# A selective-scan kernel: dt of the first direction kept in SBUF, another order of the first units, one slot fewer for B rows

### What is the reference?

```python
xs = jnp.stack([x0, x1, x0[..., ::-1], x1[..., ::-1]], axis=1)
x_dbl = jnp.einsum('bkdl,kcd->bkcl', xs, x_proj_w)
dts, Bs, Cs = jnp.split(x_dbl, [r, r + n], axis=2)
dts = jnp.einsum('bkrl,kdr->bkdl', dts, dt_projs_w)
dts = jax.nn.softplus(dts + dt_projs_b[None, :, :, None])
As = -jnp.exp(A_logs).reshape(K, d, n)

def step(hs, inp):
    xt, dt, Bt, Ct = inp
    dA = jnp.exp(dt[..., None] * As)
    hs = hs * dA + (dt * xt)[..., None] * Bt[:, :, None, :]
    y = jnp.einsum('bkdn,bkn->bkd', hs, Ct)
    return (hs, y)
...
ys = ys + xs * Ds.reshape(K, d)[None, :, :, None]
y0 = ys[:, 0] + ys[:, 2, :, ::-1]
y1 = ys[:, 1] + ys[:, 3, :, ::-1]
```

### Which lines change?

The `arena` in SBUF grows from five to six tiles of 4096 columns. The dt tiles (0, 0) and (0, 1) (orientation, third) are kept in its fifth and sixth part and no longer stored; stage 2 loads its dt rows from there, SBUF to SBUF, where they lie in these two. The other four are made first, as far as their places are free, and are stored as before. In stage 2 VectorE makes the first dt x and the first u, in two halves, with a semaphore of its own; D is built after units 1 and 2 of a quad, not 0 and 1. The ring of B rows has five slots, not six; `yout` has one buffer, not two, so `take_y` of tile X waits for the store of tile X-1; `yprev` moves into the arena. The order of the transfers in SyncE's loop is not changed.

```diff
--- before.py
+++ after.py
@@ -73,8 +73,8 @@
         "mask": sb("mask", [128, TB]),
         "d_diag": sb("d_diag", [DW, 2, DB, DW]),
         "Aneg": sb("Aneg", [128, NK * DB * NG * NP]),
-        "arena": sb("arena", [128, 5 * L]),
-        "late_stored": [sem(f"dt_late_stored_{n}") for n in range(6)],
+        "arena": sb("arena", [128, 6 * L]),
+        "late_stored": [sem(f"dt_late_stored_{n}") for n in range(4)],
     }
 
 
@@ -86,11 +86,12 @@
     SR = SEG // W
     CR = CH // W
     BATCH = 4 * CH
-    GROUPS = 2 * ZQ * 2
+    DT_ORDER = ((0, 2), (1, 0), (0, 1), (1, 1), (1, 2), (0, 0))
+    GROUPS = 2 * len(DT_ORDER)
     ctx = ExitStack()
     with ctx:
         sb, ps, sem = memory(nc, ctx)
-        early = sb("p1_early", [128, L + CT * PAD * PAD])
+        padded = sb("p1_padded", [HALF, CT, PAD, PAD])
         w_in = sb("p1_w_in", [C, CT, HALF])
         w_in_raw = sb("p1_w_in_raw", [C, CT, HALF])
         w_z_raw = sb("p1_w_z_raw", [C, CT, HALF])
@@ -121,14 +122,9 @@
         pmix = ps("p1_pmix", [128, 4, CH])
 
 
-
-        x = early[0:C, 0:L]
-        padded = early[0:HALF, L:].rearrange("p (t h w) -> p t h w", t=CT, h=PAD)
+        x = keep["arena"][0:C, 4 * L:5 * L]
         by_cols = keep["arena"][0:HALF, L:3 * L].rearrange("p (t l) -> p t l", t=CT)
-        HL = L // 2
-        dt_halves = [[early[:, 0:HL], keep["arena"][:, 4 * L:4 * L + HL]], [early[:, HL:L], keep["arena"][:, 4 * L + HL:5 * L]]]
-        dt_tiles = [None, None, keep["arena"][:, 3 * L:4 * L],
-                    keep["arena"][:, 0:L], keep["arena"][:, L:2 * L], keep["arena"][:, 2 * L:3 * L]]
+        dt_tiles = [keep["arena"][:, n * L:(n + 1) * L] for n in (4, 5, 3, 0, 1, 2)]
 
         w_loaded = sem("p1_w_loaded")
         x_loaded = [sem(f"p1_x_loaded_{e}") for e in range(NSEG)]
@@ -177,10 +173,7 @@
 
         def group(n):
 
-
-            if n < 4:
-                return 0, n % 2, n // 2
-            return n // (2 * ZQ), n // 2 % ZQ, n % 2
+            return *DT_ORDER[n // 2], n % 2
 
         def slot(n):
 
@@ -212,13 +205,9 @@
             sp.wait_ge(rows_out, 2 * NCH)
             sp.dma_start(rows[0, :, (NSEG - 1) * SEG:], xd[0:DTS, (NSEG - 1) * SEG:]).then_inc(stored, 16)
             sp.dma_start(rows[1, :, :], xd[DTS:2 * DTS, :]).then_inc(stored, 16)
-            for n in range(2):
-                _, q, b = group(n)
-                sp.wait_ge(dt_done, n + 1)
-                sp.dma_start(dts[0, q * 128:(q + 1) * 128, b * BATCH:(b + 1) * BATCH], dt_halves[q][b]).then_inc(stored, 16)
             sp.wait_ge(late_loaded, 16 * LATE)
             sp.wait_ge(cols_stored, 16 * CT)
-            sp.wait_ge(stored, 16 * (UNITS + NSEG + 1 + 2))
+            sp.wait_ge(stored, 16 * (UNITS + NSEG + 1))
 
         @block.gpsimd
         def _(pool):
@@ -330,27 +319,21 @@
                 if o and q == 1 and b == 0:
                     act.wait_ge(cols_stored, 16 * CT)
                 whole = dt_tiles[o * ZQ + q]
-                if whole is None:
-                    place, source = dt_halves[q][b], slot(n)
-                elif o:
+                if o:
                     place = whole.rearrange("p (w h) -> p w h", h=H)[:, :, b * H // 2:(b + 1) * H // 2]
                     source = slot(n).rearrange("p (h w) -> p w h", w=W)
                 else:
                     place, source = whole[:, b * BATCH:(b + 1) * BATCH], slot(n)
                 nc.scalar.activation(place, source, ACT.Softplus, bias=bdt[:, o, q:q + 1]).then_inc(dt_done, 1)
 
-            def store_pair(n):
-
-                o, q, _ = group(n)
-                act.wait_ge(dt_done, n + 2)
+            def store_dt(n):
+
+                o, q, b = group(n)
+                if b == 0 or (o == 0 and q < 2):
+                    return
+                act.wait_ge(dt_done, n + 1)
                 nc.scalar.dma_start(dts[o, q * 128:(q + 1) * 128, :], dt_tiles[o * ZQ + q]
-                                    ).then_inc(keep["late_stored"][n // 2 - 2], 16)
-
-            def store_half(n):
-                _, q, b = group(n)
-                act.wait_ge(dt_done, n + 1)
-                nc.scalar.dma_start(dts[0, q * 128:(q + 1) * 128, b * BATCH:(b + 1) * BATCH], dt_halves[q][b]
-                                    ).then_inc(keep["late_stored"][n + 2], 16)
+                                    ).then_inc(keep["late_stored"][o * ZQ + q - 2], 16)
 
             act.wait_ge(pad_zeroed, 2)
             act.wait_ge(bias_done, 1)
@@ -370,11 +353,8 @@
             take_low(1)
             for n in range(GROUPS):
                 take_dt(n)
-                if n % 2 == 0 and n > 4:
-                    store_pair(n - 2)
-            store_pair(GROUPS - 2)
-            for n in range(2, 4):
-                store_half(n)
+                if n:
+                    store_dt(n - 1)
 
         @block.tensor
         def _(pe):
@@ -440,7 +420,6 @@
                     pe.wait_ge(silu_done, UNITS)
                 if n == 1:
                     pe.wait_ge(rows_out, 2 * NCH)
-                    pe.wait_ge(dtr_done, 2)
                 need(pe, dt_done, n - 1)
                 pe.wait_ge(dtr_done, b + 1)
                 for c in range(4):
@@ -489,7 +468,7 @@
     UP = 3
     HQ = 3
     DT_RING = 3
-    REP_RING = 6
+    REP_RING = 5
     HT_RING = 4
     PARTS = 4
     PT = NTB // PARTS
@@ -525,8 +504,8 @@
         hT = sb("hT", [128, HT_RING, CH])
         D = keep["arena"][:, HQ * NP * SEG:4 * L].rearrange("p (g b n t) -> p g b n t", g=NG, b=NTB, n=NI)
         state = sb("state", [128, SQ * NP])
-        yout = sb("yout", [128, 2, CH])
-        yprev = sb("yprev", [128, 2, CH])
+        yout = sb("yout", [128, CH])
+        yprev = keep["arena"][:, 4 * L:4 * L + 2 * CH].rearrange("p (n t) -> p n t", n=2)
         dA = ps("dA", [128, 2, SEG])
         pT = ps("pT", [128, 2, CH])
         ybank = ps("ybank", [128, CH])
@@ -539,6 +518,7 @@
         yprev_loaded = [sem("yprev_loaded_even"), sem("yprev_loaded_odd")]
         y_stored = [sem("y_stored_even"), sem("y_stored_odd")]
         dtx_done = [sem(f"dtx_done_{n}") for n in range(DB)]
+        first_u = sem("first_u")
         u_done = sem("u_done")
         exp_done = sem("exp_done")
         scan_done = sem("scan_done")
@@ -552,6 +532,10 @@
         y_out = sem("y_out")
         block = ctx.enter_context(nc.Block())
 
+        def u_count(P):
+
+            return P
+
         def rep_slot(step, j):
             return (step * 4 + j) % REP_RING
 
@@ -565,16 +549,17 @@
                 if X >= DT_RING:
                     sp.wait_ge(exp_done, (X - DT_RING + 1) * NG * NP)
                     sp.wait_ge(dtx_done[(X - DT_RING) % DB], (X - DT_RING) // DB + 1)
-                if X == 2 * DB:
-                    for late in keep["late_stored"][4:]:
-                        sp.wait_ge(late, 16)
                 if X == NSEG * DB:
-                    for late in keep["late_stored"][:4]:
+                    for late in keep["late_stored"]:
                         sp.wait_ge(late, 16)
                 first = direction(step) // 2 * DI + db * DW
+                if direction(step) % 2 == 0 and first < 2 * 128:
+                    column = (4 + first // 128) * L + segment(step) * SEG
+                    source = keep["arena"][first % 128:first % 128 + DW, column:column + SEG]
+                else:
+                    source = dts[direction(step) % 2, first:first + DW, tokens(step)]
                 for ni in range(NI):
-                    sp.dma_start(dt2[ni * DW:(ni + 1) * DW, X % DT_RING, :], dts[direction(step) % 2, first:first + DW, tokens(step)]
-                                 ).then_inc(dt_loaded[X % DT_RING], 16)
+                    sp.dma_start(dt2[ni * DW:(ni + 1) * DW, X % DT_RING, :], source).then_inc(dt_loaded[X % DT_RING], 16)
 
             def load_x(X):
                 step, db = divmod(X, DB)
@@ -589,7 +574,7 @@
                 n = step * 4 + j
                 if n >= REP_RING:
                     old_step, old_j = divmod(n - REP_RING, 4)
-                    sp.wait_ge(u_done, (old_step * DB + DB - 1) * 4 + old_j + 1)
+                    sp.wait_ge(u_done, u_count((old_step * DB + DB - 1) * 4 + old_j))
                 for m in range(2):
                     for ni in range(NI):
                         row = (k // 2) * 2 * NSTATE + (2 * j + m) * NI + ni
@@ -616,7 +601,7 @@
             def store_y(X):
                 sp.wait_ge(y_out, X + 1)
                 for m in range(4):
-                    sp.dma_start(y_place(X)[m], yout[m * TB:(m + 1) * TB, X % 2, :].rearrange("p (b d) -> p b d", d=DW)
+                    sp.dma_start(y_place(X)[m], yout[m * TB:(m + 1) * TB, :].rearrange("p (b d) -> p b d", d=DW)
                                  ).then_inc(y_stored[X % 2], 16)
 
             def load_yprev(X):
@@ -664,14 +649,15 @@
             def make_dtx(X):
                 pool.wait_ge(dt_loaded[X % DT_RING], 32 * (X // DT_RING + 1))
```

(38 more changed lines are left out.)

### What does the profiler show before the change?

The page is one execution under the profiler, slowest core; times in us unless marked ns, Lnnn a source line. Parts: engine busy times, 40 slices in busy tenths (PEclk is TensorE's granted clock), DMA queues, the critical chain, the costliest instruction groups (busy, mean ns, idle before and its releaser), DMA issues. The chain is left out here.

```text
span 1409.0 us, 40931 instructions; the slowest of 8 cores (1388.3 to 1409.0 us)
## 1 busy us (share of the span) xinstructions
PE 1019.8 (72%) x17694; PEld 771.5 (55%) x17694; DVE 1162.7 (83%) x1009; ACT 954.4 (68%) x1375; POOL 1022.1 (73%) x356
## 2 busy tenths in 40 slices
PE   5983038777868878787978587887858887665675
PEld 2330037666757767576766466666646666423464
DVE  3970069999998989898999999999999999325677
ACT  2456038777967878696979688888968888532124
POOL 0000169989989999999999899999989999024204
PEclk9997559989988999898999899999998999865766
DMA  2139876546646484848476565758557570490001
GB/s 69 45 85 328 229 171 141 137 97 141 139 99 146 95 172 92 169 99 158 109 162 157 110 153 136 182 126 180 132 128 138 124 153 20 88 170 0 1 1 45
DMA packets 140698, 173.51 MB, mean 123 GB/s; under 512 B 98694, under 2 KB 108646, under 8 KB 139238
## 3 DMA queue, kind: packets, MB, share of 16 engines
q1 hardware_dynamic: 139654, 160.41, 51.6%
q10 hardware_dynamic: 864, 10.49, 2.3%
HBM read 135.71 MB, written 35.13 MB: 121 GB/s over the span
## 5 line engine op out<-in xcount | busy, mean ns | idle before, releaser
L679 POOL TENSOR_TENSOR u<-dtx,reps 128x2048 f32<-128x2048 f32 x192 | 878.6, 4593 | 54.9 <-DVE arena L734 44.7
L734 DVE TENSOR_TENSOR_SCAN arena<-dA,state,u 128x1024 f32<-128x1024 f32 x288 | 652.9, 2328 | 7.2 <-ACT dA L761 6.9
L812 PE MATMUL pT<-ident,arena 128*128 128x128 f32 x3072 | 490.3, 307 | 127.0 <-DVE arena L734 64.9
L761 ACT ACTIVATE dA<-dt,Aneg 128x1024 f32<-128x1024 f32 x384 | 433.1, 1128 | 155.5 <-DVE arena L734 129.3
L812 PEld LDWEIGHTS pT<-ident,arena 128*128 128x128 f32 x3072 | 411.8, 198 | 195.2 <-ACT hT L767 85.9
L767 ACT ACTIVATE hT<-pT 128x512 f32<-128x512 f32 x768 | 421.2, 599 | 83.9 <-PE pT L812 81.7
L825 PE MATMUL ybank<-hT,arena 128*32 128x64 f32 x12288 | 286.0, 232 | 147.5 <-ACT hT L767 106.9
L825 PEld LDWEIGHTS ybank<-hT,arena 128*32 128x32 f32 x12288 | 208.6, 115 | 214.5 <-ACT hT L767 140.2
L734 DVE TENSOR_TENSOR_SCAN arena<-dA,u 128x1024 f32<-128x1024 f32 x96 | 212.8, 2270 | 50.0 <-POOL u L679 47.6
L668 POOL TENSOR_TENSOR dtx<-dt,x 128x1024 f32<-128x1024 f32 x32 | 76.3, 2385 | 171.6 <-DMA x<-xs 171.6
L716 DVE TENSOR_TENSOR arena<-pmask,ccol 128x512 f32<-128x512 f32 x128 | 81.1, 675 | 22.9 <-PE ybank L825 22.8
(11 more groups left out here) (138 smaller groups left out, 623.1 us busy)
## 6 DMA issues: line engine op xcount, KB each, us to landing
reps<-rows SPq DMA_DIRECT2D x256, 256.0 KB, 6.7
dt<-dts SPq DMA_DIRECT2D x96, 256.0 KB, 5.1
x<-xs SPq DMA_DIRECT2D x96, 256.0 KB, 5.4
ytok<-yout SPq DMA_DIRECT2D x192, 64.0 KB, 3.6
dts<-arena ACTq DMA_DIRECT2D x4, 2048.0 KB, 26.5
yprev<-ytok SPq DMA_DIRECT2D x96, 64.0 KB, 3.7
xs<-p_by_rows SPq DMA_DIRECT2D x8, 384.0 KB, 3.0
xs<-arena SPq DMA_DIRECT2D x2, 1536.0 KB, 13.0
```

What stands on the lines that cost most here:

```text
L679: nc.gpsimd.tensor_tensor(u[:, P % UP, :, :], dtx2[:, X % 2, :].unsqueeze(1).broadcast_to([128, 2, SEG]), reps[:, rep_slot(step, j), :, :] ...
L734: nc.vector.tensor_tensor_scan(h[:, G % HQ, np, turn], dA[:, U % 2, turn], u[:, U // 2 % UP, U % 2, turn], state[:, col:col + 1] if step % ...
L761: nc.scalar.activation(dA[:, U % 2, :], dt2[:, X % DT_RING, :], ACT.Exp, scale=keep["Aneg"][:, col:col + 1]).then_inc(exp_done, 1)
L812: last = nc.tensor.transpose(pT[:, n % 2, m * 128:(m + 1) * 128], quad[:, 4 * b + m:NP * SEG:TB], keep["ident"][:, :])
```

### How long did it take before?

| what | value |
|---|---|
| time, median of 3 runs | 1408.44 us (1407.76 to 1415.92) |
| the profiled execution | 1410.82 us, span of its slowest core 1409.0 us |
| spans of the 8 cores | 1388.3 to 1409.0 us |
| VectorE busy | 1162.7 us (83%) |
| GpSimd busy | 1022.1 us (73%) |
| TensorE matmul busy | 1019.8 us (72%) |
| ScalarE busy | 954.4 us (68%) |
| VectorE scans with a carried state, L734 | 288 x 2328 ns, 652.9 us |
| GpSimd u, L679 | 192 x 4593 ns, 878.6 us |
| DMA | 173.51 MB, mean 123 GB/s |

### Did it help?

Change in run time: +13.7%.

The change makes the kernel slower: 1603.93 us, the median of 4 runs (1595.11 to 1613.09), against 1409.37 us for the kernel before, measured again beside it. The ratio is 1.137, with a 95% interval from 1.129 to 1.145, which is about 195 us. The profiled execution took 1595.11 us; the span of its slowest core is 1593.3 us, and the eight cores lie between 1559.9 and 1593.3 us.

The account below looks back on a forecast made before the run. The prediction took VectorE's direction scans, with GpSimd's u, to bound the kernel between about 205 and 1200 us. It added 190 us of stalls to 1408 us and took off 40 us of gains: 1558 us, between 1500 and 1615 us.

Parts of the forecast that it names:

- VectorE's scans and GpSimd's u run almost without a gap: Between about 205 and 1200 us the direction scans bound the kernel, two scans to one u of some 4.6 us.
- The number of stalls: ScalarE's late take of y was to leave VectorE idle once in each of steps 1 to 14, 14 times.
- When the store lands: Store of y(X-1), behind the fifth-slot wait in the queue: u done at 489.3 us, store landed at 499 to 503 us.
- When VectorE runs out of decays: While ScalarE waits to take y, VectorE has decays for its five scans only, until 491.0 us.
- The length of one stall: With ScalarE's catching up, VectorE stands idle 11 to 15 us per stall, counted as 11 to 16 us in the sum.
- The term for all the stalls: Steps 1 to 14: 14 times 11 to 16 us, 155 to 225 us, say 190, nearly all added to the time.
- A little more where TensorE comes back slowly: In the stalls, VectorE's idle time goes a little above 11 to 15 us where TensorE comes back slowly.
- The gain of the start: Before the first scan: stage 1 freed of four dt half stores, first dt not from HBM, VectorE's first u; 25 to 40 us.
- At most 10 us more: Building D one unit later in stage 2 gives at most 10 us more gain.
- Both gains together: Gain of the start and of the later D, subtracted as 40 us in the sum.
- The way to the other side: Tile X+2's u comes so early that y's store lands before ScalarE wants y; only the start's gain is left, 1370 us.

### Why was the prediction right?

The prediction gave 1558 us, between 1500 and 1615 us, and slower with a chance of 0.95. The kernel took 1603.93 us. The direction, the cause and the place were right; two terms of the sum were mis-sized, both to the same side.

The main cause of the outcome: with five slots, the second of the next step's four loads of B rows, asked for in the turn of a step's first tile X, has to wait for the first u of tile X+2. (A step has three tiles; u, from GpSimd, and the decay, from ScalarE, are the inputs of VectorE's scans; ScalarE also takes the finished y of each tile out of PSUM into yout.) All transfers of this stage are issued by one engine in a fixed order, so this wait holds back the store of y(X-1) behind it, and ScalarE, which has only one yout, may not take y(X), nor make the next decay, before that store has landed. In the changed kernel ScalarE waited 14 times for it, 205.8 us in all. When that one load was moved to the turn of the step's third tile and everything else of the change was kept, the waits for the store fell to 0.2 us and the kernel took 1405.34 us, against 1411.73 us before. With only the two cuts, five slots and one yout, made in the kernel before, it took 1617.28 us (one execution).

Point by point:

- "VectorE's scans and GpSimd's u run almost without a gap": right. VectorE had 31.3 us of idle time between 250 and 1200 us before the change, so it had nothing to give back, and its growth of 205.1 us in idle time, less 9.5 us of shorter products, comes within 2 us of the 194 us by which the 14 steps grew.
- The number of stalls, 14 (steps 1 to 14): right, 14 waits were counted.
- When the store lands: it was put 9.7 to 13.7 us behind the end of the u that frees the slot. Measured from the issue of the B rows, which follows that end at once, ScalarE took y 9.9 to 13.8 us later in the 14 stalls, 11.2 us in the mean. Right.
- When VectorE runs out of decays: this step was off. The prediction let it scan until 491.0 us in step 4 before the change, 1.7 us past the end of that u, from a row of five scans that begins at 480.00 us. That row ends there because the timeline was cut off at 490 us; the scans really went on without a gap past 500 us. ScalarE's last decay before it took y started at 484.79 us, and it feeds the fourth of these scans, which ends at 488.8 us. In the changed kernel four scans, not five, stand between VectorE's product and its idle time in that step, and VectorE ran dry before the B rows were issued in all 14 stalls. Each stall is a scan, 2.2 us, longer than this reading allows.
- The length of one stall, 11 to 16 us of idle VectorE: 12.9 to 16.8 us, 14.1 in the mean, 197.2 us in all. The error above was partly made up by the allowance for ScalarE's catching up. The term for all the stalls was 190 us (155 to 225 us), and the kernel before with five slots and one yout alone was 205.6 us slower, so this term was 16 us small.
- "A little more where TensorE comes back slowly": something of the kind is seen. Beside the 14 stalls VectorE waited another 37.9 us for the decay, in 28 short waits, where it had waited 8.3 us before. In step 4 TensorE's granted clock was 1.00 between 500 and 520 us, at its upper level of 2.4 GHz, and 0.50 from 538 to 543 us, at 1.2 GHz, after it had done next to nothing from 521 to 538 us (0.32 us busy in 17). Eight transposes took 1.97 us right after the stall and 1.16 us at 543.5 us. VectorE's next wait in that stall was 1.23 us; how much of it the clock made isn't shown.
- The gain of the start, 25 to 40 us: this step missed. 20.4 us were gained at the first scan, 9.7 us because stage 1 ended sooner and 10.7 us between that and the scan. The first dt was now read from SBUF, but its decay still started only 15.3 us after the issue (131.98 to 147.32 us), where 18.7 us passed before (141.69 to 160.35 us). Between 132 and 157 us the DMA engines were 0.93 busy with the other stores and loads, which is the likely reason; no run changed the place of dt alone.
- "At most 10 us more" for D, the masked C rows, built later: the wait before D went, 22.8 us to 0, but on the kernel with the load moved, which shows the rest of the change without the stall, VectorE waited 50.0 us for the decay between 205 and 1200 us, where it had waited 8.3 us. The total of its waits there was 51.4 us, against 41.5 us before. The wait seems to have moved, from D to the scan; that was not tested by itself.
- Both gains together were taken as 40 us. Two comparisons measure them on the slowest core: the changed kernel was 13 us faster than the kernel before with five slots and one yout (1603.93 against 1617.28 us, the latter one execution), and with the load moved it was 6 us faster than the kernel before (1405.34 against 1411.73 us, ratio 0.994 to 1.000, which is hardly clear of noise). This term was some 30 us large, and with the 16 us of the stalls it makes up the 46 us by which the kernel came out above the forecast.
- The way to the other side, that the u of tile X+2 comes early enough, didn't happen and could hardly: this u may start only when the scan has ended that also lets ScalarE make its last decay before it takes y. The u takes 4.6 us, the decay 1.1 us, and the store is issued only after the u.

What the prediction didn't see: the queue's wait also holds back the load of x. In the changed kernel the late store hides this. The kernel before with five slots alone keeps two buffers of yout; the store is harmless there, but GpSimd waits 14 times, up to 9.6 us, for the late x, and the kernel took 1499.96 us, 88 us more than before. So of the two fixes that come to mind, another yout would not have been enough, and another place in the queue is.

Where did the lead of the start go? Most of it was still there at the end, on the mean of the eight cores. In the profiled executions the first scan started at 178.1 us before and at 158.2 us with the load moved, step 1's first scan at 251.0 and 233.9 us, and the last scan ended at 1198.1 and 1184.4 us: 20, 17 and 14 us of lead. But the metric is the slowest core. Over all runs (19 and 10) the mean span of a core was 1400.5 us before and 1390.5 us with the load moved, 10 us less, while the slowest and the fastest core of a run lay 31 us apart instead of 20, so that the time fell by 6 us only. The growing wait for the decay goes with it: in the kernel with the load moved it was 20.3 us on the core that was done first, at 1361.7 us, and 50.0 and 63.0 us on the two that were done last, at 1401.6 and 1399.7 us, where before it lay between 4.4 and 18.1 us. Why the cores differ in it stays open. In the changed kernel, of a lead of 20 us at the first scan 15 were left at step 1's first scan (236.0 us): already in step 0 the wait for the slot had made dt x of step 1's first tile start 4.00 us late on the slowest core.

### What carries over to other kernels?

When a ring of buffers is made smaller, the cost isn't only in the data that it holds: look up what the wait for its slot stands in front of. Where one engine issues all transfers in program order, write down for each wait when it will be met, and see to it that no transfer behind it is wanted sooner; a load that may be asked for late belongs in the turn in which its slot is already free. Two cuts in buffering should be costed together, not each alone: here they cost 88 and 0 us apart and 206 us together, because one takes away the slack that hid the other. And where a term is read from a group in a timeline, check that the group doesn't simply end where the timeline was cut off.

### What did the runs show of the hardware?

SyncE's and ScalarE's instructions started in program order here, so a wait anywhere held all that stood behind it. The timeline of the stall shows it twice: SyncE issued the four stores of y only after the B-row loads ahead of them, and ScalarE, with a free decay buffer, made no decay until it had taken y. By the Trainium skill (Perfetto Trace Analysis, Tensor Engine Instruction) the execution queues of ScalarE, VectorE and GpSimd are strictly first in, first out; the trace agrees for ScalarE, with 17.30 us of ScalarE idle and the decay right behind at 539.69 us.

A product on VectorE that reads two tiles in SBUF is held up by GpSimd's u. The same 128x1024 product took between these times in the kernel before and in the one with five slots alone (ns, minimum, median and maximum):

```profile
L704 DVE TENSOR_TENSOR dtx<-dt,x x16: 1198/1808/8198, 214.1 to 1173.9; 128x1024 f32<-128x1024 f32 x16
```

```profile
L704 DVE TENSOR_TENSOR dtx<-dt,x x16: 1245/6914/8747, 216.5 to 1258.0; 128x1024 f32<-128x1024 f32 x16
```

It needs about 1.2 us, and with five slots the median record is 6.9 us: no idle time appears, the instruction itself looks long. Its end follows the end of a u. The product that began at 573.80 us ended at 581.98 us, 1.08 us after the u from 576.40 to 580.90 us; the one that began at 500.48 us ended at 506.87 us, 1.09 us after the u from 501.24 to 505.78 us. The first of them ran on past the end of one u at 576.25 us and through the next. The other way round, GpSimd's copy of the states took 1.19 us at 514.25 us in the changed kernel, beside VectorE's product from 513.93 to 515.38 us, and 0.18 to 0.20 us where no product ran beside it. The scans, whose decay lies in PSUM, took 2.33 us beside GpSimd's u all the time. The Trainium skill (SBUF — State Buffer, SBUF: two separate sides) calls the pair of ports that the two engines share "an **exclusive lock**, not a bandwidth split", taken by a VectorE operation with two inputs in SBUF; these rows agree with it. So a change in when GpSimd makes u can move some us per step on VectorE: 45 us more on these 16 products with five slots alone.
